# Expert stage: one row of a Gram-Schmidt step moved from the first FFN product to the second

## The chip, the core and the metric

The kernel runs on one core of one Trainium2 chip. A core has five engines that run their own instruction lists side by side and meet at semaphores: TensorE (PE in the profile; its weight loads are PEld), VectorE (DVE), ScalarE (ACT), GpSimd (POOL) and SyncE (SP), which here issues most DMAs. The metric is device time in microseconds of one execution. Three runs before the change took 1702.23, 1704.74 and 1705.16 us; the median is 1704.74.

## What is computed

The reference chains four blocks over 128 samples of 64 tokens with 256 features. Only the first block and a part of the third matter here:

```python
# block 0: each sample has an expert
h = gelu(einsum('bsh,bhi->bsi', x, Wi[expert]) + bi)      # 256 -> 1024
o = einsum('bsi,bih->bsh', h, Wo[expert]) + bo            # 1024 -> 256
r = o + x
y = layernorm(r) * gamma[expert] + beta[expert]

# block 2: bases from U and V, each 256 x 32
for i in range(32):                                        # gram_schmidt
    q = Q[:, i] / (norm(Q[:, i]) + 1e-8)
    Q[:, i] = q
    Q[:, i+1:] -= outer(q, q @ Q[:, i+1:])
basis = gram_schmidt(U) @ gram_schmidt(V).T
```

The bases depend on weights alone, so the kernel does their Gram-Schmidt steps beside block 0.

## The kernel before

The expert stage sorts the samples by expert and works on tiles of four samples (256 tokens) of one expert. There are 34 tiles for 8 experts in this data. Each engine has an outer loop over experts (`a_tiles` and the loops around it) and an inner loop over that expert's tiles, and runs its own list in the order in which it is written.

Numbers are kept as two parts, a high one and the rest (`hid_h` and `hid_l`, `uvt_h` and `uvt_l`, `wc_hi` and `wc_lo`, `xh` and `xl`); a product is three matmuls (high by high, low by high, high by low), issued by `passes`, lines 356 to 358. Line 1340 is the helper `low` of VectorE, which makes the low parts.

In one tile, TensorE does this:

- the first product: eight hidden blocks `f` of six matmuls each, from `xh`, `xl` and the expert's `wi`;
- after block 5, the row of the Gram-Schmidt step: two small matmuls with `sel` (lines 679 and 680), which wait for `sel` and `uvt_l`;
- the second product: eight blocks `c` of six matmuls, from `hid_h`, `hid_l` and `wo`; every second block waits for a split pair of hidden blocks (`a_split`);
- after `c == 3`, four transposes of the next tile's x (`a_turn`, line 627), which wait for its DMA.

ScalarE makes `uvt_h` at the start of a tile (L1019), does Gelu on each hidden block (L1023), the Square that gives the squared norm (L1029, after block 5), the high parts of the last two hidden pairs (L1034), then `yout`, the normalised result of the tile before (`normalise_out`, L999), and `xh` of the next tile (L1005).

VectorE (`a_tile`) fills `sel` (L1384), adds up the result of the tile before and its statistics (`finish`: L1377, L1353 to L1362), makes `uvt_l`, then splits the hidden pairs: pairs 0 and 1 whole (cast L1345, then `low`), pairs 2 and 3 the low part alone. `gs_dot` (L1389) stands after pair 2, `gs_step` (L1394 to L1404), which updates `uvt`, after pair 3. Last is `xl` of the next tile.

POOL makes `xb` (x plus a bias, L1765), the inverse root (L1737) and the shift (L1743), the root of the squared norm (`gs_norm`, L1771), gain and offset of `yout` (L1747, L1751), and splits a piece of later weights (L1777, L1779). SyncE then loads the next piece, stores the result, reads four slot numbers (L373) and loads four samples of x (L378) for the tile after the next.

At the start of an expert, ScalarE casts four pieces of the new weights (L1016); VectorE makes the low parts of the first two and POOL of the last two (L1785), ahead of the tile's own work.

Of the kernel before, what the change touches and what calls it, by code (L numbers as in the profile page):

```python
# [19 lines left out]
ACT = mybir.ActivationFunctionType  # L20
# [4 lines left out]
B, S, D = 128, 64, 256  # L25
E, FF = 8, 1024
NH, HD = 16, 16
R = 32
# [95 lines left out]
def build(nc, inp, const, out):  # L124
    ctx = ExitStack()
    with ctx:
        def sb(name, shape, dt=F32):
            return ctx.enter_context(nc.sbuf_tensor(name, shape, dt))
# [39 lines left out]
        start = sb("start", [P, E])  # L168
# [127 lines left out]
        uvt = xm[0:2 * R, 0, :]  # L296
        sel = sb("sel", [2 * R, 2, R], F32R)
        uvt_h = sb("uvt_h", [2 * R, D], F32R)
        uvt_l = sb("uvt_l", [2 * R, D], F32R)
# [7 lines left out]
        gs = sb("gs", [2 * R, 8])  # L307
# [8 lines left out]
        ps = ctx.enter_context(nc.psum_tensor("ps", [P, 8, 512], F32))  # L316
# [22 lines left out]
        s = sems  # L339
# [7 lines left out]
        def apart(eng, value):  # L347


            value = eng.to_reg(value)  # L350
            eng.wait_ge(s["const_in"], 16)
            return value

        def passes(pe, o, lhs, rhs, first, last):

            pe.matmul(o, lhs[0], rhs[0], start=first, stop=False)  # L356
            pe.matmul(o, lhs[0], rhs[1], start=False, stop=False)  # L357
            return pe.matmul(o, lhs[1], rhs[0], start=False, stop=last)  # L358
# [36 lines left out]
        def bounds(eng, which, e):  # L395

            tiles = A_TILES if which == 0 else C_TILES
            a = eng.value_load(start_i[0:1, which, bass.ds(e, 1)], min_val=0, max_val=tiles - 1)
            z = eng.value_load(end_i[0:1, which, bass.ds(e, 1)], min_val=1, max_val=tiles)
            return a, z  # L400
# [190 lines left out]
        def _(pe):  # L591
# [38 lines left out]
            def hidden(o, wt, xs, f):  # L630

                n = len(xs)
                for c in range(n):
                    last = passes(pe, o, [t[:, c, f * P:(f + 1) * P] for t in wt], xs[c], c == 0, c == n - 1)
                return last

            def tokens_out(o, xs, wt, c, n):

                for p in range(PAIRS):
                    last = passes(pe, o[:, p, :], [t[:, c, p * P:(p + 1) * P] for t in xs],
                                  [t[:, c, :] for t in wt], c == 0 and p == 0, c == n - 1 and p == PAIRS - 1)
                return last
# [20 lines left out]
            with pe.Fori(0, E) as e:  # L666
                g0, g1 = bounds(pe, 0, e)
                with pe.Fori(g0, g1) as g:
                    pe.wait_ge(s["a_xl"], g + 1)
                    for f in range(FC):  # L670
                        if f % (FC // 2) == 0:
                            pe.wait_ge(s["a_w_lo"], 2 * e + f // (FC // 2) + 1)
                        last = hidden(ps[:, 1 + f // 2, (f % 2) * TQ:(f % 2 + 1) * TQ], wi, xs, f)
                        if f % 2 == 1:
                            last.then_inc(s["a_fc1"], 1)
                        if f == 5:
                            pe.wait_ge(s["gs_sel"], apart(pe, g + 1))
                            pe.wait_ge(s["gs_low"], apart(pe, g + 1))
                            pe.matmul(ps[0:2 * R, 6, 0:D], sel[:, :, :], uvt_h[:, :], start=True, stop=False)
                            pe.matmul(ps[0:2 * R, 6, 0:D], sel[:, :, :], uvt_l[:, :], start=False, stop=True)\  # L680
                                .then_inc(s["gs_row"], 1)
                    pe.wait_ge(s["a_res"], g + 1)
                    for c in range(FC):
                        if c % (FC // 2) == 0:
                            pe.wait_ge(s["a_w_last"], 2 * e + c // (FC // 2) + 1)
                        if c % 2 == 0:
                            pe.wait_ge(s["a_split"], g * (FC // 2) + c // 2 + 1)
                        last = tokens_out(o_ps, [hid_h, hid_l], wo, c, FC)
                        if c == 3:
                            a_turn(g + 1)  # L690
                    last.then_inc(s["a_fc2"], 1)
# [194 lines left out]
            for c in range(KC):  # L886
                last = pe.matmul(ps[:, 1, c * D:(c + 1) * D], qv[:, c * P:(c + 1) * P], uvt[0:R, :],
                                 start=True, stop=True)
            last.then_inc(s["m_ps"], 1)
            pe.wait_ge(s["m_sb"], 1)  # L890
            for c in range(KC):
                last = pe.matmul(ps[0:R, 2, 0:D], basis_t[:, c, 0:R], basis_t[:, c, :],
                                 start=(c == 0), stop=(c == KC - 1))
            last.then_inc(s["m_ps"], 1)
            pe.wait_ge(s["m_sb"], 2)
            for c in range(KC):
                last = pe.matmul(ps[:, 3, c * D:(c + 1) * D], c_t[:, c * P:(c + 1) * P], resp_t,
                                 start=True, stop=True)
# [60 lines left out]
            for c in range(len(FIRST)):  # L959
                g0, g1 = bounds(pe, 1, c)  # L960
                with pe.Fori(0, pe.snap(g1 - g0)) as t:
                    g = tile_at(g0, t)
# [14 lines left out]
        def _(act):  # L977
# [15 lines left out]
            def normalise_out(pre, n, stored):  # L993


                act.wait_ge(s["a_out" if pre == "a" else "c_y"], stored)
                act.wait_ge(s[pre + "_shift"], n + 1)
                for p in range(PAIRS):
                    last = act.activation(yout[:, p, :], res[:, p, :], ACT.Identity, scale=rstd[:, p:p + 1],  # L999
                                          bias=shift[:, p:p + 1])  # L1000
                last.then_inc(s[pre + "_norm"], 1)
# [7 lines left out]
            with act.Fori(0, E) as e:  # L1009
                g0, g1 = bounds(act, 0, e)  # L1010
                act.wait_ge(s["a_w_in"], e * 32 + 32)
                for n in range(4):
                    if n == 2:
                        act.wait_ge(s["a_fc2"], g0)
                    hi, _, staged = w_piece(n)
                    act.activation(hi, staged, ACT.Copy).then_inc(s["a_w_hi" if n < 2 else "a_w_mid"], 1)  # L1016
                with act.Fori(g0, g1) as g:
                    act.wait_ge(s["gs_step"], g + 1)
                    act.activation(uvt_h[:, :], uvt, ACT.Copy).then_inc(s["gs_high"], 1)  # L1019
                    for f in range(FC):  # L1020
                        if f % 2 == 0:
                            act.wait_ge(s["a_fc1"], g * (FC // 2) + f // 2 + 1)
                        last = act.activation(hid[:, f, :], ps[:, 1 + f // 2, (f % 2) * TQ:(f % 2 + 1) * TQ], ACT.Gelu,  # L1023
                                              bias=cols[:, bass.ds(e * FC + f, 1)])
                        if f % 2 == 1:
                            last.then_inc(s["a_gelu"], 1)
                        if f == 5:
                            act.wait_ge(s["gs_row"], g + 1)
                            act.activation(ps[0:2 * R, 7, 0:D], ps[0:2 * R, 6, 0:D], ACT.Square,  # L1029
                                           accum_out=gs[:, 0:1]).then_inc(s["gs_norm2"], 1)  # L1030
                        if f >= 5 and f % 2 == 1:
                            j = f // 2
                            act.wait_ge(s["a_gelu"], g * (FC // 2) + j + 1)
                            act.activation(hid_h[:, 2 * j:2 * j + 2, :], hid[:, 2 * j:2 * j + 2, :], ACT.Copy)\  # L1034
                                .then_inc(s["a_hi2"], 1)
                    normalise_out("a", g, g * 16)
                    a_xhi(g + 1)
            n_a = total(act, 0)
# [211 lines left out]
        def _(dve):  # L1250
# [87 lines left out]
            def low(out_t, whole, high):  # L1338

                return dve.tensor_tensor(out_t, whole, high.bitcast(F32), ALU.subtract)  # L1340
# [46 lines left out]
            def gs_dot(i):  # L1387
                dve.wait_ge(s["gs_norm2"], i + 1)
                dve.tensor_tensor_reduce(junk, ps[0:2 * R, 6, 0:D], uvt, 1.0, 0.0, ALU.mult, ALU.add,  # L1389
                                         gs[:, 1:2]).then_inc(s["gs_dot"], 1)  # L1390
# [21 lines left out]
            def a_tile(g):  # L1412
                dve.wait_ge(s["gs_step"], g + 1)
                gs_select(g)
                finish("a", g, xb[:, :, :], 1e-12)
                dve.wait_ge(s["gs_high"], g + 1)
                low(uvt_l[:, :], uvt, uvt_h[:, :]).then_inc(s["gs_low"], 1)
                for j in range(FC // 2):
                    if j < 2:
                        dve.wait_ge(s["a_gelu"], g * (FC // 2) + j + 1)  # L1420
                        split_hidden(j, s["a_hi"], 2 * g + j + 1, s["a_split"])
                    else:
                        dve.wait_ge(s["a_hi2"], 2 * g + j - 1)
                        f = slice(2 * j, 2 * j + 2)
                        low(hid_l[:, f, :], hid[:, f, :], hid_h[:, f, :]).then_inc(s["a_split"], 1)
                    if j == 2:
                        gs_dot(g)
                gs_step(g)
                a_xlo(g + 1)

# [275 lines left out]
            for c in range(len(FIRST)):  # L1706
                g0, g1 = bounds(dve, 1, c)
                with dve.Fori(0, dve.snap(g1 - g0)) as t:
                    g = tile_at(g0, t)
# [290 lines left out]
```

## Time and profile before

| | |
|---|---|
| median of three runs | 1704.74 us |
| the profiled execution | 1708.45 us |
| its span, first to last instruction | 1706.6 us |
| TensorE busy | 1548.4 us, 91% |
| VectorE busy | 1217.4 us, 71% |
| ScalarE busy | 977.6 us, 57% |
| POOL busy | 911.8 us, 53% |
| mean granted clock of TensorE | 0.962 |

Busy shares are means over stages that differ. The expert stage takes the first third, up to some 520 us; only it is touched. A wait in the profile names the engine that ended it. The granted clock is 1.00 at 2.4 GHz and 0.50 at 1.2 GHz; a value between the two is a mean over a stretch. Matmul rows overlap: each has its own duration, and their starts lie closer together.

### The profile page before, as it was taken

To read this page: it belongs to the slowest core of one execution; us is meant where nothing else is said; L and a number is where in the kernel's file an instruction comes from. 1 tells how busy PE (TensorE), PEld (TensorE's weight loads), DVE (VectorE), ACT (ScalarE), POOL (GpSimd) and SP (SyncE) were. 2 spreads that over 40 slices of the span, in tenths; PEclk is the share of its full clock that TensorE was granted. 3 is DMA by queue.
4 is the path that set the end of the run, shared out by engine and by line. 5 is a ranking of instruction groups with operands and counts; after the bars stand their busy time and mean duration, and the time that the engine had idled before them with its cause. 6 is when DMAs were issued, how large, how long until landed. Compare 5 with 4: busy or idle time off the path is not lost.

```text
span 1706.6 us, 48158 instructions
## 1 busy us (share of the span) xinstructions
PE 1548.4 (91%) x15349; PEld 1480.0 (87%) x15350; DVE 1217.4 (71%) x2689; ACT 977.6 (57%) x1891; POOL 911.8 (53%) x824
## 2 busy tenths in 40 slices
PE   4889989988994799999999999999999999688996
PEld 2889989988893799999999999999999998587895
DVE  5567767767775487878787878787878787378765
ACT  3456456455652456565666666666666666356664
POOL 5455555555554556565656565656565653055433
PEclk9999999999996799999999999999999999899998
DMA  8321221222113424343434343434344340034322
GB/s 239 118 86 52 93 87 50 94 92 93 44 49 87 89 51 92 64 90 65 88 67 87 67 87 68 85 69 84 71 82 73 80 76 17 26 103 112 93 63 66
DMA packets 239607, 136.43 MB, mean 80 GB/s; under 512 B 156223, under 2 KB 228185, under 8 KB 239065
## 3 DMA queue, kind: packets, MB, share of 16 engines
q1 hardware_dynamic: 225689, 125.44, 32.2%
q10 hardware_dynamic: 13888, 10.62, 2.4%
q8 instruction: 15, 0.25, 0.1%
q14 instruction: 15, 0.12, 0.0%
HBM read 107.16 MB, written 28.84 MB: 80 GB/s over the span
## 4 chain that ended last, share of the span: by engine, by line
PE 71%; DVE 9%; issue 6%; ACT 4%; POOL 3%; ACTq 2%; SPq 2%; DMA 2%; DVEq 1%; POOLq 0%
PE ps L356 20%; PE ps L358 18%; PE ps L357 18%; PE ps L766 5%; PE ps L627 4%; DVE ht_h L1567 3%; PE ps L740 2%; PE ps L754 2%; DVE ht_l L1340 1%; DVE stats L1353 1%; ACT ps L1180 1%; PE ps L820 1%; POOL rstd L1933 1%; ACTq L1191 1%; PE ps L813 1%
## 5 line engine op out<-in xcount | busy, mean ns | idle before, releaser
L1340 DVE TENSOR_TENSOR hid_l<-hid,hid_h 128x512 fp32r<-128x512 f32 x264 | 186.9, 711 | 149.4 <-ACT hid_h L1109 81.2
L356 PE MATMUL ps<-xh,wc_hi 128*128 128x256 f32 x720 | 214.3, 298 | 28.0 <-DVE xl L1340 16.2
L357 PE MATMUL ps<-xl,wc_hi 128*128 128x256 f32 x720 | 207.2, 288 | 0.0
L358 PE MATMUL ps<-xh,wc_lo 128*128 128x256 f32 x720 | 207.2, 288 | 0.0
L1737 POOL TENSOR_TENSOR rstd<-vare,minus_half 128x2 f32<-128x2 f32 x99 | 82.3, 831 | 233.3 <-DVE vare L1362 233.3
L1023 ACT ACTIVATE hid<-ps,cols 128x256 f32<-128x256 f32 x272 | 114.1, 471 | 155.4 <-PE ps L358 155.4
L356 PE MATMUL ps<-wc_hi,hid_h 128*128 128x256 f32 (+1 forms) x680 | 199.3, 293 | 2.1 <-DVE hid_l L1340 2.1
L357 PE MATMUL ps<-wc_lo,hid_h 128*128 128x256 f32 (+1 forms) x680 | 196.0, 288 | 0.0
L358 PE MATMUL ps<-wc_hi,hid_l 128*128 128x256 f32 (+1 forms) x680 | 195.6, 288 | 0.0
L1883 POOL TENSOR_TENSOR stage<-stage,amax 128x1024 f32<-128x1024 f32 x64 | 122.1, 1908 | 115.4 <-DVE amax L1529 115.4
L356 PEld LDWEIGHTS ps<-xh,wc_hi 128*128 128x128 f32 x720 | 140.9, 196 | 43.0 <-DVE xl L1340 21.1
L1861 POOL TENSOR_TENSOR stage<-stage,maskf 128x1024 f32<-128x1024 f32 x64 | 164.3, 2587 | 0.3 <-DMA stage<-fside_Bx16xSxS 0.3
L356 PE MATMUL ps<-ht_h,wb_hi 128*128 128x256 f32 x512 | 149.6, 292 | 11.6 <-DVE ht_l L1340 11.6
L356 PE MATMUL ps<-wb_hi,hid_h 128*128 128x256 f32 x512 | 154.3, 301 | 0.0
L358 PE MATMUL ps<-wb_hi,hid_l 128*128 128x256 f32 x512 | 144.8, 283 | 0.0
L357 PE MATMUL ps<-wb_lo,hid_h 128*128 128x256 f32 x512 | 144.6, 282 | 0.0
L358 PE MATMUL ps<-ht_h,wb_lo 128*128 128x256 f32 x512 | 143.6, 280 | 0.0
L357 PE MATMUL ps<-ht_l,wb_hi 128*128 128x256 f32 x512 | 143.4, 280 | 0.0
L358 PEld LDWEIGHTS ps<-xh,wc_lo 128*128 128x128 f32 x720 | 141.6, 197 | 0.0
L357 PEld LDWEIGHTS ps<-xl,wc_hi 128*128 128x128 f32 x720 | 141.6, 197 | 0.0
L356 PEld LDWEIGHTS ps<-wc_hi,hid_h 128*128 128x128 f32 x680 | 134.7, 198 | 2.3 <-DVE hid_l L1340 2.3
L357 PEld LDWEIGHTS ps<-wc_lo,hid_h 128*128 128x128 f32 x680 | 134.6, 198 | 0.0
(276 smaller groups left out, 5104.7 us busy)
## 6 DMA issues: line engine op xcount, KB each, us to landing
stage<-fside_Bx16xSxS SPq DMA_DIRECT2D x124, 256.0 KB, 5.1
ada<-emb_dram SPq DMA_DIRECT2D x124, 128.0 KB, 2.9
xin<-x SPq DMA_DIRECT2D x144, 64.0 KB, 2.1
l_out<-yout SPq DMA_DIRECT2D x35, 256.0 KB, 2.3
out<-stage SPq DMA_DIRECT2D x140, 64.0 KB, 2.0
shared<-l_out ACTq DMA_DIRECT2D x34, 256.0 KB, 2.8
stage<-L_cond_Wi SPq DMA_DIRECT2D x8, 1024.0 KB, 5.0
stage<-L_cond_Wo SPq DMA_DIRECT2D x8, 1024.0 KB, 7.5
```

Of the source, the lines that this page charges most:

```text
L356: pe.matmul(o, lhs[0], rhs[0], start=first, stop=False)
L357: pe.matmul(o, lhs[0], rhs[1], start=False, stop=False)
L358: return pe.matmul(o, lhs[1], rhs[0], start=False, stop=last)
L627: last = pe.transpose(dst[:, c, p * P:(p + 1) * P], src[:, p, c * P:(c + 1) * P], ident)
L740: last = pe.matmul(scores[b2 * S:(b2 + 1) * S, r, n * S:(n + 2) * S] .rearrange("q (h k) -> q h k", h=2), qt[r * 32:(r + 1) * 32, c, t0:t0 ...
L766: last = pe.matmul(pv_ps[p][b2 * S:(b2 + 1) * S, c * 4 + r, :], prob_t[:, p * KC + c, r, b2 * S:(b2 + 1) * S], vblk[:, p, b2, c * 4 + r, : ...
L1023: last = act.activation(hid[:, f, :], ps[:, 1 + f // 2, (f % 2) * TQ:(f % 2 + 1) * TQ], ACT.Gelu, bias=cols[:, bass.ds(e * FC + f, 1)])
L1340: return dve.tensor_tensor(out_t, whole, high.bitcast(F32), ALU.subtract)
L1567: dve.tensor_copy(ht_h[:, :, :], ht[:, :, :]).then_inc(s["b_hth"], 1)
L1737: pool.tensor_tensor(to[:, :], of[:, :], minus_half[:, :], ALU.pow).then_inc(sem_rstd, 1)
L1861: pool.tensor_tensor(v, v, maskf[:, p:p + 1, :].to_broadcast([P, NH, S]), ALU.add)\
L1883: pool.tensor_tensor(v, v, amax[:, p, :].rearrange("q (h o) -> q h o", o=1).to_broadcast([P, NH, S]), ALU.subtract).then_inc(s["b_sub"], 1)
```

## The change

On TensorE, the pair of matmuls for the Gram-Schmidt row goes from behind hidden block 5 of the first product to behind block 1 of the second. On ScalarE, `uvt_h` goes from the start of the tile to behind Gelu of block 3, and the Square from behind block 5 to behind the last high part, ahead of `yout`. On VectorE, `uvt_l` goes from ahead of the split pairs to behind pair 1, and `gs_dot` from behind pair 2 to behind pair 3. POOL's and SyncE's lists stay as they are, and every instruction keeps its operands and semaphores. The hunks below are of TensorE (two), ScalarE and VectorE, in this order.

```diff
@@ -673,12 +673,6 @@
-                        if f == 5:
-                            pe.wait_ge(s["gs_sel"], apart(pe, g + 1))
-                            pe.wait_ge(s["gs_low"], apart(pe, g + 1))
-                            pe.matmul(ps[0:2 * R, 6, 0:D], sel[:, :, :], uvt_h[:, :], start=True, stop=False)
-                            pe.matmul(ps[0:2 * R, 6, 0:D], sel[:, :, :], uvt_l[:, :], start=False, stop=True)\
-                                .then_inc(s["gs_row"], 1)
@@ -686,6 +680,12 @@
+                        if c == 1:
...
@@ -1015,8 +1015,6 @@
-                    act.wait_ge(s["gs_step"], g + 1)
-                    act.activation(uvt_h[:, :], uvt, ACT.Copy).then_inc(s["gs_high"], 1)
                     for f in range(FC):
...
-                        if f == 5:
-                            act.wait_ge(s["gs_row"], g + 1)
...
+                        if f == 3:
+                            act.wait_ge(s["gs_step"], g + 1)
+                            act.activation(uvt_h[:, :], uvt, ACT.Copy).then_inc(s["gs_high"], 1)
...
+                    act.wait_ge(s["gs_row"], g + 1)
+                    act.activation(ps[0:2 * R, 7, 0:D], ps[0:2 * R, 6, 0:D], ACT.Square,
+                                   accum_out=gs[:, 0:1]).then_inc(s["gs_norm2"], 1)
                     normalise_out("a", g, g * 16)
@@ -1413,8 +1413,6 @@
-                dve.wait_ge(s["gs_high"], g + 1)
-                low(uvt_l[:, :], uvt, uvt_h[:, :]).then_inc(s["gs_low"], 1)
                 for j in range(FC // 2):
...
-                    if j == 2:
-                        gs_dot(g)
+                    if j == 1:
+                        dve.wait_ge(s["gs_high"], g + 1)
+                        low(uvt_l[:, :], uvt, uvt_h[:, :]).then_inc(s["gs_low"], 1)
+                gs_dot(g)
                 gs_step(g)
```

VectorE in one tile, from the variance on, as it stands before the change (`hid` is the hidden layer, `xm` here holds `uvt`, `gs` the small numbers of the step):

```order
L1362 TENSOR_SCALAR vare<-mv 128x2
L1340 TENSOR_TENSOR uvt_l<-xm,uvt_h 64x256
L1420 ISA
L1345 CAST hid_h<-hid 128x512
L1340 TENSOR_TENSOR hid_l<-hid,hid_h 128x512
L1420 REGISTER_ALU
L1345 CAST hid_h<-hid 128x512
L1340 TENSOR_TENSOR hid_l<-hid,hid_h 128x512 x2
L1389 ISA xm,gs<-ps,xm 64x256
L1389 ISA gs 64x1
L1340 TENSOR_TENSOR hid_l<-hid,hid_h 128x512
L1394 TENSOR_SCALAR gs<-gs 64x1
```

The same place after the change:

```order
L1362 TENSOR_SCALAR vare<-mv 128x2
L1418 ISA
L1345 CAST hid_h<-hid 128x512
L1340 TENSOR_TENSOR hid_l<-hid,hid_h 128x512
L1418 REGISTER_ALU
L1345 CAST hid_h<-hid 128x512
L1340 TENSOR_TENSOR hid_l<-hid,hid_h 128x512
L1340 TENSOR_TENSOR uvt_l<-xm,uvt_h 64x256
L1340 TENSOR_TENSOR hid_l<-hid,hid_h 128x512 x2
L1389 ISA xm,gs<-ps,xm 64x256
L1389 ISA gs 64x1
L1394 TENSOR_SCALAR gs<-gs 64x1
```

`uvt_l` has moved behind the first two split pairs, and the dot (L1389) behind the last one.

ScalarE in one tile, from Gelu of blocks 4 and 5 to `yout`, before the change (`ps,gs<-ps` is the Square):

```order
L1023 ACTIVATE hid<-ps,cols 128x256
L1029 ACTIVATE ps,gs<-ps 64x256
L1034 ACTIVATE hid_h<-hid 128x512
L1022 REGISTER_ALU
L1023 ISA
L1023 ACTIVATE hid<-ps,cols 128x256
L1023 ISA
L1023 ACTIVATE hid<-ps,cols 128x256
L1034 ACTIVATE hid_h<-hid 128x512
L996 REGISTER_ALU
L999 ACTIVATE yout<-res,shift,rstd 128x256 x2
```

And after it:

```order
L1021 ACTIVATE hid<-ps,cols 128x256
L1031 ACTIVATE hid_h<-hid 128x512
L1020 REGISTER_ALU
L1021 ISA
L1021 ACTIVATE hid<-ps,cols 128x256
L1021 ISA
L1021 ACTIVATE hid<-ps,cols 128x256
L1031 ACTIVATE hid_h<-hid 128x512
L1034 ACTIVATE ps,gs<-ps 64x256
L996 REGISTER_ALU
L999 ACTIVATE yout<-res,shift,rstd 128x256 x2
```

The Square has moved from between two pieces of the hidden layer to directly ahead of `yout`.

## Rows read from the trace of the kernel before

**Rows 1.** Waits of TensorE, 38 to 520 us: total us, times, longest
```profile
PE ps L679 <- DVE uvt_l L1340: 23.0, 8, 3.8
PE ps L356 <- DVE wc_lo L1340: 11.3, 7, 1.7
PE ps L627 <- DMA xin<-x: 5.5, 2, 5.4
```

**Rows 2.** The chain, L627 rows (first transposes of a tile): start us, us, what
```profile
91.76 0.45 PE ps L627 x4
...
111.65 0.44 PE ps L627 x4
...
124.16 0.44 PE ps L627 x4
...
136.67 0.44 PE ps L627 x4
...
487.71 0.66 PE ps L627 x4
```

**Rows 3.** Stretches: us, busy us of each engine, granted TensorE clock, DMA share, GB/s
```profile
96.70:101.20 4.50, 4.49 (x36) 4.37 (x36) 3.65 (x5) 3.20 (x7) 4.08 (x2) 1.00 0.25 80
104.20:111.40 7.20, 7.20 (x38) 6.87 (x38) 4.53 (x13) 3.45 (x8) 2.29 (x4) 0.58 0.56 187
...
470.30:474.80 4.50, 4.50 (x38) 4.33 (x37) 3.60 (x10) 3.45 (x8) 1.37 (x3) 1.00 0.19 58
124.40:136.50 12.10, 12.10 (x100) 11.78 (x99) 8.82 (x23) 6.77 (x16) 6.34 (x8) 1.00 0.17 51
```

**Rows 4.** Timeline, TensorE, second expert's first tile: start, us, what [idle before]
```profile
170.94 0.28 PE L358 MATMUL ps<-xh,wc_lo 128*128 128x256 f32 x1
173.96 0.30 PE L679 MATMUL ps<-uvt_h,sel 64*64 64x256 f32 x1 [2.74 <-DVE uvt_l L1340]
```

**Rows 5.** Timeline, VectorE: an ordinary tile, then the second expert's first
```profile
125.87 1.04 DVE L1384 CAST sel<-cst 64x64 fp32r x1
...
172.33 1.49 DVE L1340 TENSOR_TENSOR uvt_l<-xm,uvt_h 64x256 fp32r<-64x256 f32 x1
173.74 0.41 DVE L1345 CAST hid_h<-hid 128x512 fp32r<-128x512 f32 x1
174.19 0.69 DVE L1340 TENSOR_TENSOR hid_l<-hid,hid_h 128x512 fp32r<-128x512 f32 x1
...
182.09 0.18 DVE L1384 CAST sel<-cst 64x64 fp32r x1
```

**Rows 6.** Timeline, POOL, the same two places
```profile
125.58 1.29 POOL L1751 TENSOR_TENSOR yout<-yout,shared 128x512 f32<-128x512 f32 x1 [0.18 <-POOL yout L1747]
...
172.28 1.25 POOL L1765 TENSOR_TENSOR xb<-xin,shared 128x512 f32<-128x512 f32 x1
```

**Rows 7.** Timeline, ScalarE, an ordinary tile
```profile
132.65 0.37 ACT L1029 ACTIVATE ps<-ps 64x256 f32<-64x256 f32 x1
132.95 0.19 ACT L1029 ACTIVATION_READ_ACCUMULATOR ps<-ps 64x1 f32 x1
...
134.80 0.63 ACT L1034 ACTIVATE hid_h<-hid 128x512 fp32r<-128x512 f32 x1
135.34 1.08 ACT L999 ACTIVATE yout<-res,shift,rstd 128x256 f32<-128x256 f32 x2
```

**Rows 8.** Timeline, SyncE's queue, the x loads of two tiles
```profile
144.71 2.48 SPq L378 DMA_DIRECT2D xin<-x  x4
...
173.76 2.48 SPq L378 DMA_DIRECT2D xin<-x  x4
```

**Rows 9.** The chain, first and last x load of a late tile
```profile
483.50 0.53 SPq L378
...
485.53 2.13 DMA xin<-x
```

**Rows 10.** Timeline, TensorE, the transposes of an ordinary tile
```profile
149.02 0.60 PE L627 MATMUL ps<-cst,xin 128*128 128x128 f32 x4
```

More of the change, by code:

```diff
@@ L688, in _ @@
                         last = tokens_out(o_ps, [hid_h, hid_l], wo, c, FC)
+                        if c == 1:
+                            pe.wait_ge(s["gs_sel"], apart(pe, g + 1))
+                            pe.wait_ge(s["gs_low"], apart(pe, g + 1))
+                            pe.matmul(ps[0:2 * R, 6, 0:D], sel[:, :, :], uvt_h[:, :], start=True, stop=False)
+                            pe.matmul(ps[0:2 * R, 6, 0:D], sel[:, :, :], uvt_l[:, :], start=False, stop=True)\
+                                .then_inc(s["gs_row"], 1)
                         if c == 3:
@@ L1026, in _ @@
                             last.then_inc(s["a_gelu"], 1)
-                        if f == 5:
-                            act.wait_ge(s["gs_row"], g + 1)
-                            act.activation(ps[0:2 * R, 7, 0:D], ps[0:2 * R, 6, 0:D], ACT.Square,
-                                           accum_out=gs[:, 0:1]).then_inc(s["gs_norm2"], 1)
+                        if f == 3:
+                            act.wait_ge(s["gs_step"], g + 1)
+                            act.activation(uvt_h[:, :], uvt, ACT.Copy).then_inc(s["gs_high"], 1)
                         if f >= 5 and f % 2 == 1:
```

## The prediction

> **What bounds the kernel now.** I read the waits of TensorE in the expert stage first, then the chain of work, then the granted clock, and then the single instructions around one gap.
>
> The waits [rows 1] name three things that TensorE waited for between 38 and 520 us. It waited 23.0 us in 8 places for uvt_l, the low half of the Gram-Schmidt matrix; the longest, 3.8 us, is in the very first tile, so the other seven take 19.2, or 2.74 each. It waited 11.3 us in 7 places for the first half of an expert's low weights, and 5.5 us for rows of x. So TensorE bounds this stage, and its waits stand at the start of each expert and hardly anywhere else.
>
> The chain [rows 2] shows the same in its transposes, one group per tile. An ordinary tile takes 12.51 us (124.16 to 136.67). Over an expert's start it is 19.89 (91.76 to 111.65). From 91.76 to 487.71 lie 28 tiles (the chain has a row for each but one): 395.95 us, where 28 x 12.51 would be 350.3. So seven expert starts cost 45.6 us more than ordinary tiles. Waiting explains 11.3 + 19.2 = 30.5 of that.
>
> The other 15.1 us is TensorE's clock [rows 3]. After the wait for weights it runs on at 1.00, that is at 2.4 GHz. After the wait for uvt_l it has a mean of 0.58 in one expert's first tile: for most of that stretch it was granted only 1.2 GHz. In the last expert's first tile it stayed at 1.00. I looked at all seven: it fell at six of the gaps of 2.74 us and at none of those of about 1.6 us. One fall costs 15.1 / 6 = 2.5 us.
>
> **The change, part by part.** POOL's list is unchanged; the same instructions run, so nothing is saved in work. What moves is where TensorE waits.
>
> *The gap at an expert's start.* Take the second one. TensorE ends hidden block 5 at 170.94 + 0.28 = 171.22 and resumes with the Gram-Schmidt pair at 173.96, when uvt_l is done [rows 4]. After the change it goes on with blocks 6 and 7: 12 matmuls at 12.10 / 100 = 0.121 us [rows 3], to 172.67. The next thing it needs is the first split pair of hid. That is now the first VectorE work after the statistics, at the place where uvt_l stands.
>
> VectorE could start that pair at 172.33, but uvt_l, which starts there now, takes 1.49 us and ends at 173.82 [rows 5], 0.29 after POOL's xb (172.28 to 173.53) [rows 6]. The pair's cast may be held up in the same way: the cast of sel takes 0.18 us alone, and 1.04 at 125.87 [rows 5], where it ends within 0.04 us of POOL's 128x512 addition (125.58 + 1.29) [rows 6]. So I let the cast end at 173.82 too. The subtraction follows 0.04 later, as it does now (173.74 + 0.41, then 174.19), and takes 0.69: 174.55. TensorE starts 0.14 after its releaser, as now (173.82, then 173.96): 174.69. The new gap is 174.69 - 172.67 = 2.02 us. Its ends: 0.94 if nothing holds the cast (172.33 + 0.45 + 0.69 + 0.14 = 173.61), and 2.35 if the pair starts only where it does today (174.88 + 0.14). I take 2.02, since uvt_l is the nearest row to an operation of VectorE at that moment. That saves 0.72 us x 7 = 5.0 us (2.7 to 12.6).
>
> The Trainium skill, in "SBUF — State Buffer", section "Who interferes with whom", says that VectorE casts in a two-port mode and GpSimd lock the same pair of ports, and that the one that comes second waits for the whole instruction of the other. The 1.04 us of the sel cast agrees with it; without such a lock the gap would be the 0.94 above, and the saving 12.6 instead of 5.0.
>
> *The clock.* The new gap lies between the gaps that never cost the clock (1.6) and those that did six times in seven (2.74). I take 3 falls instead of 6: 3 x 2.5 = 7.5 us saved. The ends are 0 (six falls remain) and 15.1 (none).
>
> *The moved pair itself.* It now needs uvt_l after block 1 of the second product. TensorE gets there at 174.69 + 12 x 0.121 = 176.14. VectorE does the second split pair (174.88 - 173.74 = 1.14, so to 175.69) and then uvt_l, 0.41 us where nothing holds it up, with 0.14 to release: 176.24. So 0.1 us late, 7 x 0.1 = 0.7 us lost (0 to 1.4). In ordinary tiles all of this has over a microsecond to spare.
>
> *The Square and what stands behind it.* On ScalarE the Square now stands ahead of yout, and it waits for TensorE. Behind yout there is a long ring: POOL's gain, offset and weight piece, then SyncE's piece, store, slot reads and four x loads, then the transposes of the next tile. In an ordinary tile yout starts at 135.34 [rows 7], SyncE issues the x loads at 144.71 [rows 8], their last packet lands 485.53 + 2.13 - 483.50 = 4.16 us later [rows 9], at 148.87, with about 0.05 to release, and the transposes start at 149.02 [rows 10]. The slack is 0.1 us. Now yout starts 1.33 us before the chain's transposes (136.67). After the change the pair ends 12 matmuls and a start-up, some 1.6 us, ahead of them; the Square holds ScalarE for 0.37 [rows 7] and a little, so yout starts about 1.2 before: 0.13 later than now. At the upper end it must also pay the accumulator read (0.19) and the 0.54 that yout now needs behind the copy (134.80 to 135.34): 0.83 later. Beyond 0.1 this stalls the transposes, but only in every second tile, because a stall gives the next load that much time. I take 0.05 x 17 tiles, and 0.3 x 7 for the tile after an expert's start, whose predecessor becomes shorter: 3.0 us lost (0 to 12). The x load of the start itself, issued at 173.76 [rows 8], lands at 177.9; the transposes would come at about 178.1: hidden, with nothing to spare.
>
> *Late VectorE work.* The dot and the step now follow all splits. The Square ends about 1.1 us before the transposes, POOL's root takes some 0.6 and the step some 1.5 as today, so uvt is written about 1 us after they start; xl, which comes next, waits until about then anyway for xh. Cost nothing; if later, TensorE has over a microsecond before it needs xl.
>
> *The first tile* still ends its first half on x (the 5.4 us in rows 1), so its shorter wait only lengthens that one: nothing.
>
> *Sum:* -5.0 - 7.5 + 0.7 + 3.0 = -8.8 us. The profiled run of 1708.45 us would become 1699.7. It stands 3.7 above the median of the runs, 1704.74, from which I forecast **1696 us**.
>
> **Rivals.**
> 1. *The whole clock comes back.* A gap of 2.0 might not cost it at all: for this, the seven gaps of 1.6 that cost nothing; against, six of seven falls only 0.7 us above. -5.0 - 15.1 + 3.7 = -16.4: 1688.
> 2. *None comes back.* The gap keeps three quarters of its length, and the falls stay: -5.0 + 3.7 = -1.3: 1703. The gap has then only moved from the pair to the first split.
> 3. *The cast isn't held by POOL.* It is a different instruction from uvt_l, and the hid_h casts of ordinary tiles take 0.41 beside a POOL root. Gap 0.94, no falls: -12.6 - 15.1 + 3.7 = -24: 1681. Against it: the sel cast.
> 4. *Slower: the x ring takes over.* If yout comes 0.83 later and the transposes of every tile wait for x, 33 x 0.73 = 24.1 us are lost against 12.5 - 0.7 won: about 1717. For it, the slack of 0.1 us; against, that the Square is short and that a stall should repay itself in the next tile. It decides from (11.8 + 3.4) / 33 = 0.46 us per tile.
>
> **How the numbers follow.** The forecast case, with one to five falls left, gets 0.45 and by itself spans 1690 to 1701. Rival 1 gets 0.25, rival 2 0.15, rival 3 0.07, rival 4 0.08. A measurement of this kernel can tell 0.2%, 3.4 us, from no change; 1701.3 to 1708.1 is the same. Faster is the forecast case, rivals 1 and 3 and a fifth of rival 2: 0.80. The rest of rival 2 is the same, 0.12; slower is rival 4, 0.08. The range reaches from a little below rival 1 to just above rival 2, 1686 to 1704, and leaves out rivals 3 and 4.
>
> **What would show it.** In the changed kernel's waits, uvt_l should vanish or be under 0.2 us each, and TensorE should wait for hid_l once per expert, 2.0 us each; 0.9 would be rival 3. The seven expert starts should cost about 34 us above ordinary tiles instead of 45.6, with two to four falls of the clock. The cast of hid_h in an expert's first tile should take about 1.5 us and end just after POOL's xb. Transposes should wait for x in some tiles, by a few tenths; waits in every tile, or ordinary tiles clearly over 12.51 us, would be rival 4. The prediction is wrong if the first split isn't what TensorE waits for next.

## The result and the profile after

The changed kernel takes 1698.15 us (median of 8 runs, 1693.71 to 1700.01) beside 1704.12 us of the kernel before (8 runs, 1701.78 to 1706.88): a ratio of 0.996, 95% interval 0.9947 to 0.9972. The profiled execution took 1700.01 us, its span 1698.2.

The waits of TensorE between 38 and 520 us, now, where [rows 1] stood (total us, times, longest):

```profile
PE ps L356 <- DVE hid_l L1340: 16.6, 8, 3.0
PE ps L356 <- DVE wc_lo L1340: 10.7, 7, 1.7
PE ps L627 <- DMA xin<-x: 6.5, 2, 6.3
```

The row of uvt_l is gone, and a new one, the first split pair of an expert, has taken its place: 16.6 us instead of 23.0. Without the very first tile (3.0) it is 13.6 for seven starts, 1.94 each. The 0.2 us by which the last row exceeds its longest wait is a wait at 476.31, the second tile of the last expert.

The chain of work, first transposes of a tile, as in [rows 2]:

```profile
91.42 0.49 PE ps L627 x4
108.19 0.44 PE ps L627 x4
120.70 0.60 PE ps L627 x4
133.37 0.44 PE ps L627 x4
...
176.60 0.44 PE ps L627 x4
189.11 0.44 PE ps L627 x4
...
476.31 0.66 PE ps L627 x4
```

The same 28 tiles now take 384.89 us (91.42 to 476.31), not 395.95: 11.1 less. The start of the second expert (91.42 to 108.19) costs 16.77 - 12.51 = 4.26 above an ordinary tile, against 7.38 before. All seven starts, read in the same way, cost 4.26, 5.61, 4.18, 4.25, 5.71, 5.43 and 4.50: 33.9 in all, where it was 45.6. The last figure is read over two tiles, since the chain has no row between them; by the single transposes that start costs 4.24. The 21 ordinary tiles take 0.7 us more than 21 x 12.51.

Stretches with the granted clock (us, busy us of TensorE, weight loads, VectorE, ScalarE and POOL, clock, DMA share, GB/s), as in [rows 3], at four of the starts:

```profile
104.60:110.00 5.40, 5.40 (x43) 5.08 (x44) 4.77 (x14) 2.05 (x5) 2.33 (x4) 1.00 0.50 159
171.50:177.00 5.50, 5.50 (x32) 4.94 (x33) 3.65 (x11) 1.46 (x4) 1.30 (x3) 0.69 0.47 153
286.20:294.00 7.80, 7.50 (x48) 7.29 (x48) 6.91 (x11) 4.63 (x11) 7.46 (x4) 0.78 0.14 46
348.60:354.00 5.40, 5.40 (x31) 4.84 (x32) 3.83 (x12) 1.46 (x4) 1.51 (x3) 0.68 0.52 145
```

The first of these kept 2.4 GHz throughout; each of the others has a part at 1.2. A fourth fall comes at 403.7 us, in the gap that ends at 404.23. So the clock fell at four starts of seven, where it was six.

The single instructions, TensorE, VectorE and POOL (start, us, what, idle before), where [rows 4 to 6] stood (the start at 171 us, in those rows as in these, is the third expert's; the second's is at 97 to 104 us):

```profile
171.46 0.43 PE L356 MATMUL ps<-wc_hi,hid_h 128*128 128x256 f32 x1 [2.37 <-DVE hid_l L1340]
...
286.19 0.39 PE L356 MATMUL ps<-xh,wc_hi 128*128 128x256 f32 x1 [1.74 <-DVE wc_lo L1340]
...
294.17 0.39 PE L356 MATMUL ps<-wc_hi,hid_h 128*128 128x256 f32 x1 [0.47 <-DVE hid_l L1340]
...
169.18 1.50 DVE L1345 CAST hid_h<-hid 128x512 fp32r<-128x512 f32 x1
170.71 0.69 DVE L1340 TENSOR_TENSOR hid_l<-hid,hid_h 128x512 fp32r<-128x512 f32 x1
...
169.13 1.26 POOL L1765 TENSOR_TENSOR xb<-xin,shared 128x512 f32<-128x512 f32 x1
```

VectorE's cast starts 0.05 us behind POOL's xb and takes 1.50 us instead of 0.41; it ends 0.29 after xb. This is what uvt_l did in [rows 5, 6]. The other two TensorE rows belong to another start: there the clock fell at the gap of 1.74 ahead of the *first* product. TensorE then ran that product more slowly while VectorE was the one to be waited for, so only 0.47 us were left to wait at the second, and the fall cost next to nothing (that start: 4.25).

Last, ScalarE and POOL in an ordinary tile, as in [rows 7]:

```profile
187.52 0.35 ACT L1034 ACTIVATE ps<-ps 64x256 f32<-64x256 f32 x1 [0.21 <-PE ps L687]
187.80 0.19 ACT L1034 ACTIVATION_READ_ACCUMULATOR ps<-ps 64x1 f32 x1
187.90 1.08 ACT L999 ACTIVATE yout<-res,shift,rstd 128x256 f32<-128x256 f32 x2
...
189.18 1.29 POOL L1747 TENSOR_TENSOR yout<-yout,shared 128x512 f32<-128x512 f32 x1 [0.57 <-ACT yout L999]
```

yout starts 1.21 us ahead of the tile's transposes (189.11); it was 1.33.

### The profile page after: what moved, and what is told of

Same layout as the page of the kernel before. It is cut to its first block, busy times and chain, and to the rows that moved or that the text cites. A ratio compares the mean times of both kernels' runs of the same rounds, so it can differ in the third digit from the quotient of the medians.

```text
span 1698.2 us, 48158 instructions
## 1 busy us (share of the span) xinstructions
PE 1547.3 (91%) x15349; PEld 1476.8 (87%) x15350; DVE 1232.4 (73%) x2689; ACT 981.5 (58%) x1891; POOL 911.2 (54%) x824
## 4 chain that ended last, share of the span: by engine, by line
PE 70%; DVE 10%; issue 8%; ACT 3%; POOL 3%; ACTq 2%; SPq 2%; DMA 1%; DVEq 1%; POOLq 0%
PE ps L356 20%; PE ps L357 17%; PE ps L358 17%; PE ps L766 5%; PE ps L627 4%; DVE ht_h L1567 3%; PE ps L740 2%; PE ps L754 2%; DVE ht_l L1340 1%; DVE stats L1353 1%; ACT ps L1180 1%; PE ps L820 1%; POOL rstd L1933 1%; DVE hid_l L1340 1%; ACTq L1191 1%
## 5 line engine op out<-in xcount | busy, mean ns | idle before, releaser
L356 PE MATMUL ps<-xh,wc_hi 128*128 128x256 f32 x720 | 208.3, 289 | 26.9 <-DVE xl L1340 15.6
L356 PE MATMUL ps<-wc_hi,hid_h 128*128 128x256 f32 (+1 forms) x680 | 203.3, 299 | 18.6 <-DVE hid_l L1340 18.6
L1737 POOL TENSOR_TENSOR rstd<-vare,minus_half 128x2 f32<-128x2 f32 x99 | 77.8, 786 | 231.9 <-DVE vare L1362 231.9
```

What stands on the lines that cost most here:

```text
L1737: pool.tensor_tensor(to[:, :], of[:, :], minus_half[:, :], ALU.pow).then_inc(sem_rstd, 1)
```

## The experiments

The theory after this: two things pay, a shorter gap and a clock that falls less often; the gap is set by POOL's place ahead of the first cast; the Square costs little because the ring behind yout just closes. Ratios are to the kernel before, timed on the same chip as the kernel in question. "The 28 tiles" are always those from 91.42 to 476.31 above. "Extra" matmuls multiply x by x into a half of a PSUM bank that nobody reads.

### Is it the clock? Extra matmuls in the gap, before and after

`fill_before` is the kernel before, with the gap at an expert's start filled:

```diff
+            def fill(n):
+                for _ in range(n):
+                    pe.matmul(ps[:, 7, TQ:2 * TQ], xh[:, 0, 0:P], xh[:, 0, :], start=True, stop=True)
...
                         if f == 5:
+                            if first:
+                                fill(20)
                             pe.wait_ge(s["gs_sel"], apart(pe, g + 1))
```

> The kernel before, with 20 extra matmuls on TensorE (x by x into an unused half of a PSUM bank) ahead of the Gram-Schmidt pair, in the first tile of each expert alone. They fill some 2.4 of the 2.74 us that TensorE waits there. If the lost time at an expert's start is in large part the clock, TensorE stays at 2.4 GHz at the seven starts, the waits shrink to about 0.3 us but the tile does not get shorter by them, and the kernel gains what the falls cost, 10 to 15 us: 1690 to 1694, faster than the changed kernel (1698). If the clock follows something else than these gaps, it stays at 1704.

`fill_after` is the changed kernel with 13 such matmuls ahead of the first product of an expert's first tile and 15 ahead of the second; `peel_after` is its control, with the first tile written as a loop of its own and no extra matmul. `fill_before` has that loop too, and no control of its own:

```diff
-                with pe.Fori(g0, g1) as g:
+                def tile(g, first):
...
+                with pe.Fori(g0, pe.snap(g0 + 1)) as g:
+                    tile(g, True)
+                with pe.Fori(pe.snap(g0 + 1), g1) as g:
+                    tile(g, False)
```

> The changed kernel, with such extra matmuls in the first tile of each expert alone: 13 ahead of its first product (1.6 of the 1.3 to 1.7 us there) and 15 ahead of its second (1.8 of the 2.0 to 2.4 us there). By the clock theory no fall is left at the seven starts (four are there in the changed kernel's trace), which cost 1.5 us each above the others: 4 to 6 us faster than the changed kernel, 1692 to 1694. Rival: the rest of the changed kernel's cost at a start is the waiting alone, and it stays at 1698.

> The changed kernel with TensorE's first tile of each expert written out as a loop of its own, without extra matmuls: the control of the two runs above. Both theories: 1698, within 2 us; if the second copy of the code costs something by itself, it shows here.

Measured: `fill_before` 1695.68 us, ratio 0.9944 (0.9927 to 0.9960); `fill_after` 1694.72, 0.9932 (0.9915 to 0.9948); `peel_after` 1696.46, 0.9949 (0.9933 to 0.9966). The waits of TensorE between 90 and 480 us, of `fill_before` and then of `fill_after`:

```profile
PE ps L356 <- DVE wc_lo L1351: 11.4, 7, 1.6
PE ps L685 <- DVE uvt_l L1351: 2.9, 7, 0.4
```

```profile
PE ps L356 <- DVE hid_l L1353: 2.2, 7, 0.4
```

Neither has a fall of the clock at any of the seven starts; `peel_after` has four, like the changed kernel. `fill_before` moves nothing: TensorE resumes at the same event as before, but at 2.4 GHz, and its 28 tiles take 384.17 us, 11.8 less than before. So the falls had cost about 11.8 us, and the fill alone gives as much as the change. `fill_after` gets 381.37, 3.5 less than the changed kernel and 3.8 less than its control `peel_after` (385.19). By the medians it is 1.7 us faster than that control, and the intervals of the two ratios overlap. That the clock is a cause by itself is shown by `fill_before`.

### The changed kernel again

> The changed kernel once more, unchanged, as the neighbour of the three kernels that run with it. Theory: the start gaps are set by data alone and repeat to 0.1 us, while which of them cost the clock varies a little from run to run: 3 to 5 falls at the seven starts, 384 to 386 us from the second tile's transposes to the last's, ratio 0.995 to 0.997. If instead the same four starts fall again, the place of the falls is fixed by the program.

1697.68 us, ratio 0.9953 (0.9937 to 0.997). The 28 tiles take 385.39 us. The clock falls at three starts: behind gaps of 2.38, 2.00 and 2.37, and not behind others of 2.00, 1.99, 2.38 and 2.39. With the first profile that makes 6 falls in 13 gaps of 1.98 to 2.39, and at different starts, so the place in the program doesn't decide it. The length shifts the odds, as a count over the traces of all these kernels shows: the clock fell behind 2 of 92 waits of 1.28 to 1.78 us ahead of a product, behind 4 of 19 gaps of 1.98 to 2.01, 4 of 5 of 2.16 to 2.17, 14 of 27 of 2.37 to 2.40, and 11 of 14 of 2.70 to 2.76. The gaps themselves, which I had expected to repeat to 0.1 us, did not: at the third, fifth and seventh start 2.0 and 2.4 changed places. A gap of 2.0 comes with 1.6 to 1.75 ahead of the first product, one of 2.4 with 1.3.

### What sets the gap? uvt_l, the sel cast, xb, the third piece of weights

`low_early` puts uvt_l back ahead of the split pairs and leaves the rest of the change:

```diff
+                dve.wait_ge(s["gs_high"], g + 1)
+                low(uvt_l[:, :], uvt, uvt_h[:, :]).then_inc(s["gs_low"], 1)
                 for j in range(FC // 2):
...
-                    if j == 1:
-                        dve.wait_ge(s["gs_high"], g + 1)
-                        low(uvt_l[:, :], uvt, uvt_h[:, :]).then_inc(s["gs_low"], 1)
```

> The changed kernel with uvt_l put back ahead of the split pairs on VectorE; all else as in the change. My theory: the first split pair starts after uvt_l again, 0.3 to 0.4 us later, so TensorE waits 2.3 to 2.8 us for it at each of the seven starts instead of 2.0 to 2.4, and the clock falls at one or two more of them: 3 to 5 us slower than the changed kernel, 1701 to 1703. Rival: the order on VectorE does not matter since POOL's xb holds it up anyway and only TensorE's move does; then the waits and the time stay, 1698.

1710.02 us, ratio 1.0022 (1.0010 to 1.0035): slower than before, which I hadn't expected. Its VectorE, at a start and in the next tile, and then its chain:

```profile
172.78 1.49 DVE L1340 TENSOR_TENSOR uvt_l<-xm,uvt_h 64x256 fp32r<-64x256 f32 x1
174.19 0.41 DVE L1345 CAST hid_h<-hid 128x512 fp32r<-128x512 f32 x1
...
188.03 0.42 DVE L1340 TENSOR_TENSOR uvt_l<-xm,uvt_h 64x256 fp32r<-64x256 f32 x1 [1.79 <-ACT uvt_h L1027]
```

```profile
111.14 0.44 PE ps L627 x4
123.88 0.44 PE ps L627 x4
```

At the starts it does what was expected: uvt_l is held in place of the cast, and the wait for hid_l is 2.70 to 2.72. What I had missed is that the change makes uvt_h later too, behind Gelu of block 3. In every ordinary tile VectorE now waits 1.79 us for it ahead of the first split, TensorE's second product starts 0.2 late, and a tile takes 12.74. By its trace the 28 tiles take 394.93 us, 10.0 more than the changed kernel's: 3.8 in the 21 ordinary tiles and 6.2 at the starts, where five of seven gaps cost the clock. That is 1.0 less than before, so these tiles don't show why its median lies above the kernel before. Beside the changed kernel it loses in both places: the parts of the change only work together.

`sel_late` moves the cast of sel behind the second pair:

```diff
-                dve.wait_ge(s["gs_step"], g + 1)
-                gs_select(g)
...
                     if j == 1:
+                        dve.wait_ge(s["gs_step"], g + 1)
+                        gs_select(g)
```

> The changed kernel with the cast of sel (1.5 to 1.9 us in an expert's first tile, where it stands ahead of the result, the statistics and the splits) moved on VectorE to just ahead of uvt_l. If POOL's work on the shared ports is what sets the first split (my theory: cast held until xb ends, 0.04 us after it in the changed kernel), the statistics come 1.5 us earlier but the first split hardly does: waits of 1.8 to 2.2 us, 1696 to 1699. If VectorE's own list sets it, the wait falls by 1.5 us to 0.5 to 0.9, no clock is lost at the starts, and the kernel gains 10 us or more: 1686 to 1688.

1697.95 us, ratio 0.9955 (0.9941 to 0.9969), the time of the changed kernel, and waits for hid_l of 1.71 to 2.40. POOL and VectorE at the third expert's start:

```profile
163.73 5.38 POOL L1785 TENSOR_TENSOR wc_lo<-stage,wc_hi 128x1024 fp32r<-128x1024 f32 x2 [0.33 <-ACT wc_hi L1016]
...
166.72 2.42 DVE L1361 TENSOR_SCALAR neg_mean<-mv 128x2 f32<-128x2 f32 x1
169.06 0.16 DVE L1362 TENSOR_SCALAR vare<-mv 128x2 f32<-128x2 f32 x1
169.13 1.50 DVE L1345 CAST hid_h<-hid 128x512 fp32r<-128x512 f32 x1
```

VectorE comes to the statistics 1.9 us earlier, and then an operation on two elements a partition takes 2.42 us and ends at 169.14, 0.03 after POOL's weight pieces. A shorter list for VectorE gives nothing while POOL stands there.

`xb_late` moves POOL's xb, in an expert's first tile alone, behind the root and the shift:

```diff
+                    if not first:
+                        add_bias()
...
                     def gs_norm():
+                        if first:
+                            add_bias()
...
                     a_finish(g, gs_norm)
```

> The changed kernel with POOL's xb moved behind the root and the shift, in the first tile of each expert alone. If the cast of the first split pair waits for xb to leave the ports, it now runs at once in 0.4 us, the first split is ready 1.1 us earlier and TensorE's wait for it falls to about 1.0 us. If the cast was late for another reason, the wait stays at 2.0 to 2.4. In both cases the x load behind xb starts some 1.6 us later, so the transposes of that tile should wait for x, some 1.5 to 2.5 us, which gives the gain back: 1697 to 1702 in all.

1702.48 us, ratio 0.9984 (0.9968 to 1.0000). VectorE at a start, and the waits of TensorE from 90 to 480 us:

```profile
171.56 0.41 DVE L1345 CAST hid_h<-hid 128x512 fp32r<-128x512 f32 x1
...
173.07 1.81 DVE L1340 TENSOR_TENSOR hid_l<-hid,hid_h 128x512 fp32r<-128x512 f32 x1
174.81 0.41 DVE L1340 TENSOR_TENSOR uvt_l<-xm,uvt_h 64x256 fp32r<-64x256 f32 x1
```

```profile
PE ps L627 <- DMA xin<-x: 9.4, 7, 1.4
PE ps L356 <- DVE hid_l L1340: 8.3, 7, 1.3
PE ps L686 <- DVE uvt_l L1340: 6.4, 7, 0.9
```

With xb out of the way the cast takes 0.41 us, the wait for hid_l falls to 1.2 on average (0.91 to 1.31), and the clock falls at no start: the lock is shown. But xb now holds the second pair's subtraction (1.81 instead of 0.69), uvt_l comes late by 0.91, and the x load, which waits for xb, late by 1.3. The Trainium skill, "SBUF — State Buffer", section "Who interferes with whom", counts a VectorE instruction with two inputs in SBUF among those that GpSimd's reads can hold; the 1.81 us agrees.

`third_on_dve` lets VectorE make the third low piece of an expert's weights, so that POOL has only one:

```diff
+                    dve.wait_ge(s["a_w_mid"], 2 * e + 1)
...
+                    low(lo, staged, hi).then_inc(s["a_w_third"], 2)
...
-                a_weight_lo(e, 2)
```

> At an expert's start POOL makes the low parts of the last two pieces of weights, then xb, which holds VectorE's first cast. Here VectorE makes the third of the four low parts and POOL only the last one. Theory (POOL's place ahead of the first cast sets the gap): POOL reaches xb some 1.3 us earlier, is done with it when VectorE's cast of hid_h comes, the cast takes 0.41 instead of 1.50, the wait for hid_l falls from about 2.3 to about 1 us, with at most two falls of the clock: 3 to 9 us faster than the changed kernel. Rival (VectorE's own list sets the gap): VectorE has 1.4 us more to do ahead of the statistics, the first split comes no earlier, the wait stays at 2 us or grows, and the time is within 2 us of the changed kernel or above it.

`third_fill` adds 13 and 8 extra matmuls to it, as above:

> The kernel third_on_dve, and in each expert's first tile 13 extra matmuls (x by x, into a half of a PSUM bank that nobody reads) ahead of the first product and 8 ahead of the second, where TensorE waits anyway. They compute nothing that is used. Theory: the gaps no longer cost the clock, so the seven starts cost only their waits; 1 to 4 us faster than third_on_dve, or, if VectorE's list sets the gap there, 3 to 6 faster than the changed kernel. Rival: with the shorter gap the clock no longer falls anyway, and the extra matmuls only cost what sticks out of the gaps, 0 to 3 us slower than third_on_dve.

`third_on_dve`: 1698.27 us, ratio 0.9953 (0.9937 to 0.9969), no faster than the changed kernel, as the rival had it. Its VectorE and POOL:

```profile
166.60 1.73 DVE L1387 CAST sel<-cst 64x64 fp32r x1 [0.58 <-issue]
...
170.38 0.41 DVE L1348 CAST hid_h<-hid 128x512 fp32r<-128x512 f32 x1
...
165.10 3.18 POOL L1796 TENSOR_TENSOR wc_lo<-stage,wc_hi 128x1024 fp32r<-128x1024 f32 x1 [1.30 <-ACT wc_hi L1019]
169.11 1.26 POOL L1776 TENSOR_TENSOR xb<-xin,shared 128x512 f32<-128x512 f32 x1 [0.83 <-DVE res L1380]
```

The cast is free (0.41), but VectorE, with the third piece, reaches it only at 170.38, as xb ends (169.11 + 1.26); the wait for hid_l is 1.77 to 2.17, and the clock falls at four starts. xb waits 0.83 us for VectorE's result of the tile before. So work pushed from POOL to VectorE moves the limit with it. That VectorE's own list is the limit isn't shown: its cast of sel took 1.73 us here, not 0.18, and ended 0.05 after POOL's weight piece (165.10 + 3.18), so POOL still held VectorE, one place earlier. This edit and `sel_late` together weren't tried. `third_fill`: 1692.0 us, ratio 0.9928 (0.9912 to 0.9945), 6.3 below `third_on_dve` where 1 to 4 was expected, no fall at the starts, waits of 0.75 to 0.95; the 28 tiles take 379.86 us. It is the fastest of all, though its interval overlaps that of `fill_after`.

### How close is the ring behind yout?

`square_late` moves the Square behind yout:

```diff
+                    normalise_out("a", g, g * 16)
                     act.activation(ps[0:2 * R, 7, 0:D], ps[0:2 * R, 6, 0:D], ACT.Square,
                                    accum_out=gs[:, 0:1]).then_inc(s["gs_norm2"], 1)
-                    normalise_out("a", g, g * 16)
```

> The changed kernel with the Square behind yout instead of ahead of it on ScalarE. yout starts some 0.6 us earlier, but POOL's list has the root of the Square ahead of the gain, so the gain starts 0.4 to 0.7 us later than in the changed kernel. If the ring gain, offset, piece, store, x load, transposes has 0.1 us of slack as I read it, the transposes of every second tile wait 0.3 to 0.6 us for x: 4 to 8 us slower than the changed kernel, 1702 to 1706. Rival: the x loads have room, and the time stays at 1698.

1698.99 us, ratio 0.9957 (0.994 to 0.9975): the time of the changed kernel, a miss. ScalarE and POOL in the tile whose transposes stand at 188.34:

```profile
186.44 1.08 ACT L999 ACTIVATE yout<-res,shift,rstd 128x256 f32<-128x256 f32 x2
187.43 0.36 ACT L1035 ACTIVATE ps<-ps 64x256 f32<-64x256 f32 x1
...
187.99 0.54 POOL L1771 TENSOR_TENSOR gs<-gs,half 64x1 f32<-64x1 f32 x1 [5.14 <-ACT ps L1035]
188.50 1.30 POOL L1747 TENSOR_TENSOR yout<-yout,shared 128x512 f32<-128x512 f32 x1
```

yout is 0.7 us earlier, but POOL's list has the root ahead of the gain, and the root still needs the Square. The gain starts 0.16 behind the transposes, instead of 0.07, without the idle 0.57.

`ring_delay` and `ring_delay2` add a second small root on POOL, of data of its own, ahead of the gain and behind it:

```diff
                         pool.tensor_tensor(gs[:, 2:3], gs[:, 0:1], half[0:2 * R, :], ALU.pow)\
                             .then_inc(s["gs_norm"], 1)
+                        pool.tensor_tensor(spare[0:2 * R, :], half[0:2 * R, :], half[0:2 * R, :], ALU.pow)
```

> The changed kernel with a second small root of POOL, on data of its own, directly behind the root of the squared norm in every tile: POOL's gain, offset and weight piece, and with them SyncE's loads of x, come later by its length, about 0.5 us. Theory (the ring behind yout closes with about 0.1 us to spare): transposes wait for x in about every second ordinary tile by some 0.4 us, ordinary tiles take 12.65 to 12.75 us on average instead of 12.54, 4 to 6 us slower than the changed kernel in all. Rival (the ring has half a microsecond or more to spare): no wait for x in ordinary tiles, within 1 us of the changed kernel.

> ring_delay put the extra root of POOL where POOL waits for yout anyway (0.57 us idle), so nothing came later. Here it stands behind the gain, with nothing to hide it: offset, weight piece and x loads come 0.35 to 0.55 us later in every tile. Theory (the ring behind yout closes with no slack in ordinary tiles, and a stall gives the next load that much time): every second ordinary tile takes some 0.4 to 0.5 us longer, the 21 ordinary tiles between the second tile's transposes and the last's take 4 to 5 us more than 21 x 12.51 (the changed kernel: 0.7), 4 to 5 us slower than the changed kernel. Rival one (the stall doesn't repay itself): every ordinary tile takes 0.4 us longer, 8 to 10 us in all. Rival two (half a microsecond of slack): ordinary tiles stay at 12.54.

`ring_delay`: 1700.92 us, ratio 0.9969 (0.9957 to 0.9982), and 385.01 us for the 28 tiles, like the changed kernel. It told nothing of the ring: the extra root filled the 0.57 us in which POOL waits for yout, and the gain kept its place. `ring_delay2`: 1705.68 us, ratio 1.0 (0.9991 to 1.001). POOL, and the waits of TensorE between 90 and 480 us:

```profile
191.18 1.29 POOL L1748 TENSOR_TENSOR yout<-yout,shared 128x512 f32<-128x512 f32 x1 [0.58 <-ACT yout L1000]
192.43 0.54 POOL L1750 TENSOR_TENSOR spare<-half 64x1 f32<-64x1 f32 x1
192.94 1.29 POOL L1754 TENSOR_TENSOR yout<-yout,shared 128x512 f32<-128x512 f32 x1
```

```profile
PE ps L628 <- DMA xin<-x: 0.8, 4, 0.2
```

The offset stands 1.76 us behind the gain, not 1.47: 0.29 of delay. The transposes then come, mostly in turn, 12.56 and 12.7 to 12.9 us apart, and the 21 ordinary tiles take 266.8 us, 4.1 above 21 x 12.51; by the same rows, the starts of the transposes, the changed kernel has 1.1. So the ring does close with next to no slack, and a stall repays itself in the next tile: the theory's alternation, at the low end of its 4 to 5 us. By the ratios the kernel as a whole lost 0.4 to 0.5%, 7 to 8 us, against the changed one; the ordinary tiles explain 3.0 of it, and the rest isn't settled: rival one's 8 to 10 us would fit the total, but not the ordinary tiles, of which only about every other one is longer.

## Why the prediction was right, and where it wasn't

- **The gap.** As forecast, TensorE's next need was the first split pair, the cast was held by POOL's xb and ended 0.29 behind it, and the gap, 2.02 on paper, was 1.98 to 2.39 in six starts (2.18 on average) and 0.47 in the one where the clock had fallen ahead of it. The price of a start without a fall went from 4.68 (the last one before, 17.19 us between the transposes at 457.69 and 474.88; 4.74 to 4.77 in `fill_before`) to 4.18 to 4.26: about 0.5 x 7 = 3.5 us saved, 5.0 forecast. The gap ahead of the first product, which I took as fixed at 1.6, moved too: 1.28 or 1.7.
- **The clock.** The forecast of 7.5 us came out by luck: its two factors were wrong. Before, falls cost 11.8 us by `fill_before`, not the 15.1 that I got by taking the waits from the start costs: even a start without a fall costs some 0.3 more than its waits (4.68 beside 1.64 + 2.74). After, four falls were left, not three; three cost 5.61 + 5.71 + 5.43 - 3 x 4.22 = 4.1 us and the fourth nothing, where three at 2.5 were forecast. 11.8 - 4.1 = 7.7.
- **The moved pair.** 0.7 forecast, no wait recorded. At the second expert's start, with the clock kept, uvt_l ended at 105.83 and the pair began at 106.12; it was not late.
- **The Square and the x ring.** This term was mis-sized: 3.0 us forecast, 0.7 measured. yout came 1.21 ahead of the transposes, as I had worked out, and ordinary tiles lost 0.03 each, where I had looked for waits of a few tenths in some. One wait for x is on record among the 28 tiles, 0.24 us at 476.31, the tile after the seventh start, and it was 0.16 there before. What failed is "0.3 x 7 for the tile after an expert's start": the other six of those tiles take 12.51 or 12.52 by the chain (108.19 to 120.70, 176.60 to 189.11), and the group of transposes that ends them is at most 0.16 longer (0.60 at 120.70, 0.44 at 189.11). `ring_delay2` shows that the mechanism is there, and that 0.29 us more would have cost 3 us.
- **Late VectorE work.** The step ends at 190.15 (189.67 + 0.48), xh at 190.19, xl starts at 190.22: free, as said.
- **The first tile.** Its wait went from 3.8 to 3.0 us and the one for x from 5.4 to 6.3: nothing gained, as said.
- **The total.** The terms give 11.1 us less in the 28 tiles by the trace, 8.8 forecast: the ring cost 2.3 and the pair 0.7 less than forecast, the gap gave 1.5 less and the clock 0.2 more, and some 0.6 us isn't placed. The span is only 8.4 shorter, and most of the other 3 us was lost behind the stage, where nothing was changed. From the matmuls of line 740 in the chain (547.58 before, 536.71 after, 538.75 in the second profile) to the end it took 1159.0, 1161.5 and 1159.1 us, and 1155.9 to 1163.9 over the traces of all these kernels: the loss lies within that spread. That the time came near the forecast is in part luck, since errors of both signs met. The profiled run of 1700.01 is near the forecast 1699.7; the medians differ by 6.0, and the median, 2.1 above the forecast 1696, is well inside the range.

Of the rivals, the first (the whole clock back) and the second (none) fell with the four falls; the third (the cast not held) fell with the 1.50 us, and `xb_late` shows what it would have looked like; the fourth (the ring) didn't decide here, and `ring_delay2` shows its price.

## What to carry to other kernels

When a wait is moved, cost what is late next, and look for the lock that held the old instruction: the one that takes its place meets it too. At gaps like those of 2.0 to 2.8 us here, of which a part cost the clock, filling them with matmuls that nobody reads is a cheaper change than reordering three engines, and a test by which the clock's share is told from the wait's. Before adding or removing work on an engine, see whether it idles there: a root in 0.57 us of idle time cost nothing, and the same root one instruction later 3 us in the ordinary tiles.

## What the runs showed of the hardware that I hadn't expected

The clock fell behind gaps of 1.72 (`peel_after`) and 1.74 us, though 90 other waits of 1.28 to 1.78 kept it, and stayed up behind others of 2.39 and one of 2.74: in the two profiles of the same kernel, 6 falls in 13 gaps of 1.98 to 2.39, at different starts. A fall cost between nothing (behind VectorE's work) and 2.7 us (19.97 for a start before, 17.27 with its gap filled). And which of VectorE and POOL comes first, by 0.02 to 0.04 us at the seven starts of the changed kernel, goes with who pays: POOL's 192-column subtraction took 1.64 us where VectorE's low part of the weights had started 0.04 ahead of it, and 0.60 in an ordinary tile; at the starts where it was held, the gap ahead of the first product was 1.28 instead of 1.7, and the next one 2.4 instead of 2.0.
